# Layer 2's capacity-limited feed-forward: the gather and scatter expert stage in place of one-hot pick matmuls

### What does this kernel compute?

```python
G = max(num_tokens // MAX_GROUP_SIZE, E)          # 8
S = num_tokens // G                               # 200
C = max(int(TOP_K * CAPACITY_FACTOR * S / E), MIN_EXPERT_CAPACITY)   # 62
probs = jax.nn.softmax(logits, axis=-1)
gate, idx = jax.lax.top_k(probs, TOP_K)           # TOP_K = 2
idx_kf = jnp.swapaxes(idx, 1, 2).reshape(G, TOP_K * S)
mask = jax.nn.one_hot(idx_kf, E, dtype=jnp.int32)
prio = jnp.cumsum(mask, axis=1) * mask - 1
...
dispatch = jax.nn.one_hot(prio_se, C, dtype=x.dtype)
combine = dispatch * gate_se[..., None].astype(x.dtype)
expert_in = jnp.einsum('gsec,gsd->egcd', dispatch, xg)
h = jax.nn.relu(jnp.einsum('egcd,edf->egcf', expert_in, wi))    # 192 -> 768
expert_out = jnp.einsum('egcf,efd->egcd', h, wo)                # 768 -> 192
out = jnp.einsum('gsec,egcd->gsd', combine, expert_out)
```

### What does the change do?

`layer2_ffn` keeps its routing and its ranks. The masks of the two picks are set to zero where the rank reaches the capacity, the probabilities are multiplied with the masks that remain, and `experts` is called with them. The one-hot picking, the expert loop of its own and `add_back` are gone. `experts` now counts slots from 1, so that a dropped pair, whose slot comes out as 0, falls into no column and no lane. The weights of Layer 2 are laid out in one packed array as those of the other layers, without the columns behind the down weights.

```diff
@@ experts @@
-                                                                    bias=wt[:, v, EXTRA_AT + m:EXTRA_AT + m + 1])
+                                                                    bias=wt[:, v, EXTRA_AT + m:EXTRA_AT + m + 1] if WIDTH > EXTRA_AT else 0.0)
...
-                one(nc.vector.tensor_tensor(taken[:], taken[:], part[:], ALU.add))
+                one(nc.vector.scalar_tensor_tensor(flat(taken[:]), flat(taken[:]), 1.0, flat(part[:]), ALU.add, ALU.add))
...
-                one(nc.vector.tensor_scalar(column[:], slot[:], 1.0 / 128, 1.0 / 512 - 0.5, ALU.mult, ALU.add))
+                one(nc.vector.tensor_scalar(column[:], slot[:], 1.0 / 128, 1.0 / 512 - 0.5 - 1.0 / 128, ALU.mult, ALU.add))
...
-                    for dst_, of, n, done in ((in_column, column, NQ, column_done), (in_lane, lane, 128, lane_done)):
-                        nc.vector.tensor_tensor(dst_[:, at, :], w["count"][0:TILE, 0:n].unsqueeze(1).to_broadcast([TILE, KT, n]),
+                    for dst_, of, lo, n, done in ((in_column, column, 0, NQ, column_done), (in_lane, lane, 1, 128, lane_done)):
+                        nc.vector.tensor_tensor(dst_[:, at, :], w["count"][0:TILE, lo:lo + n].unsqueeze(1).to_broadcast([TILE, KT, n]),
...
@@ layer2_ffn @@
-            route(t, xT_tile(t, HALF), gates(t, w["L2_gate"], HALF), E, 2, masks=m, total=total, probs=prob)
...
-        add_back(t, combine, t.h, lambda b, i: given[:, b, bass.ds(i, 1), :])
+        m = [t.sbuf(f"choice{j}", size, st) for j in range(2)]
+        share = t.sbuf("share2", size, st)
+        total = t.sbuf("total", [TILE, TILES], st)
+        route(t, xT_tile(t, HALF), gates(t, w["L2_gate"], HALF), E, 2, masks=m, total=total, probs=share)
...
+            @block.vector
             def _(dve):
...
+                dve.wait_ge(ranked, 1)
+                for j in range(2):
+                    for par in range(2):
+                        nc.vector.scalar_tensor_tensor(view(m[j], par), rank(2 * j + par), CAPACITY - 0.5, view(m[j], par),
+                                                       ALU.is_lt, ALU.mult).then_inc(dropped, 1)
+                dve.wait_ge(dropped, 4)
+                nc.vector.tensor_tensor(chosen[:], m[0][:], m[1][:], ALU.add).then_inc(kept, 1)
+                dve.wait_ge(kept, 1)
+                nc.vector.tensor_tensor(share[:], share[:], chosen[:], ALU.mult)
+        experts(t, "L2", t.x, t.h, m, share, E, ACT.Relu, gated=False)
@@ layout @@
-    a["c_count"] = np.tile(np.arange(128, dtype=np.float32), (128, 1))
+    a["c_count"] = np.tile(np.arange(129, dtype=np.float32), (128, 1))
...
-    a["L2_up"] = stacked([halves(x) for x in f["L2_ffn_wi"]])
-    a["L2_down"] = stacked([rows128(x) for x in f["L2_ffn_wo"]])
+    a["L2_packed"] = stacked([expert_weights([f["L2_ffn_wi"][e]], f["L2_ffn_wo"][e]) for e in range(L2_EXPERTS)])
```

More of the change, by code:

```diff
@@ L2046, in layer2_mixer @@
     heads_attention(t, t.w["L2_qkv"], "L2_proj", t.h, unit=True)
-GROUPS2, SLOTS2, CAPACITY = 8, 64, 62
-PAIRS2 = GROUPS2 // 2
+GROUPS2, CAPACITY = 8, 62
 L2_EXPERTS = 8
@@ L2056, in layer2_ffn @@
     nc, w = t.nc, t.w
-    E, M = L2_EXPERTS, HIDDEN // 128
+    E = L2_EXPERTS
     size = [TILE, TILES, E]
@@ L2060, in layer2_ffn @@
     with ExitStack() as st:
[L2061 to L2066, removed]
-            route(t, xT_tile(t, HALF), gates(t, w["L2_gate"], HALF), E, 2, masks=m, total=total, probs=prob)
[L2069 to L2155, removed]
-                    act.sem_inc(combine_done, 2)
-                    with act.Fori(0, GROUPS2) as g:
-                        for k in range(2):
-                            act.wait_ge(filled, g + 2)
-                            act.sem_inc(t.passed, 1)
-                            nc.scalar.activation(taken[:, k, :, bass.ds(g, 1), :].rearrange("p e g c -> p e (g c)"),
-                                                 t.bank[k][0:HALF, :].rearrange("p (e c) -> p e c", e=E), ACT.Identity).then_inc(taken_done, 1)
-                        for u in range(2):
-                            act.wait_ge(turned, 2 * g + u + 3)
-                            act.sem_inc(t.passed, 1)
-                            nc.scalar.activation(combine[:, :, bass.ds(TILE * (2 * g + u), TILE)],
-                                                 t.bank[2 + u][:, 0:4 * TILE].rearrange("p (b n) -> p b n", n=TILE),
-                                                 ACT.Identity).then_inc(combine_done, 1)
@@ L2169, in layer2_ffn @@
-        given = t.sbuf("given", [128, E // 2, GROUPS2, DIM], st)
-        inner = ExitStack()
-        wu = t.sbuf("wu2", [HALF, 2, 2, HIDDEN], inner)
-        wd = t.sbuf("wd2", [128, 2, M, DIM], inner)
-        hid = t.sbuf("hid2", [128, 2, M, GROUPS2 * SLOTS2], inner)
-        loaded, used = [t.sem("loaded_even"), t.sem("loaded_odd")], [t.sem("used_even"), t.sem("used_odd")]
-        up_done, hid_done, down, given_done = t.sem("up_done"), t.sem("hid_done"), t.sem("down"), t.sem("given_done")
@@ L2176, in layer2_ffn @@
-        with t.block() as block:
-            @block.sync
-            def _(sp):
-                for v in range(2):
-                    sp.dma_start(wu[:, v], t.args["L2_up"][v]).then_inc(loaded[v], 16)
-                    sp.dma_start(wd[:, v], t.args["L2_down"][v]).then_inc(loaded[v], 16)
-                with sp.Fori(0, E // 2 - 1) as i:
-                    for v in range(2):
-                        sp.wait_ge(used[v], i + 1)
-                        at = bass.ds(2 * i + v + 2, 1)
-                        sp.dma_start(wu[:, v], t.args["L2_up"][at].rearrange("a p k m -> (a p) k m")).then_inc(loaded[v], 16)
-                        sp.dma_start(wd[:, v], t.args["L2_down"][at].rearrange("a p m d -> (a p) m d")).then_inc(loaded[v], 16)
+        m = [t.sbuf(f"choice{j}", size, st) for j in range(2)]
@@ new lines, in layer2_ffn @@
+        share = t.sbuf("share2", size, st)
+        total = t.sbuf("total", [TILE, TILES], st)
+        route(t, xT_tile(t, HALF), gates(t, w["L2_gate"], HALF), E, 2, masks=m, total=total, probs=share)
+        chosen = t.sbuf("kept2", size, st)
+        ranked, dropped, kept = t.sem("ranked"), t.sem("dropped"), t.sem("kept")
+        with t.block() as block:
+            view = lambda x, par: x[:].rearrange("p (g a) e -> p g a e", a=2)[:, :, par, :]
+            rank = lambda b: t.bank[b][0:TILE, 0:GROUPS2 * E].rearrange("p (g e) -> p g e", e=E)
@@ L2189, in _ @@
             @block.tensor
             def _(pe):
-                pe.sem_inc(down, 2 * PAIRS2)
-                with pe.Fori(0, E // 2) as i:
-                    for v in range(2):
-                        e = 2 * i + v
-                        pe.wait_ge(loaded[v], 32 * i + 32)
-                        for m_ in range(M):
-                            pe.wait_ge(hid_done, M * e + m_ + 1)
-                            for k in range(2):
-                                last = nc.tensor.matmul(t.bank[m_ % 2][:, :], wu[:, v, k, 128 * m_:128 * (m_ + 1)],
-                                                        taken[:, k, bass.ds(e, 1), :, :].rearrange("p a g c -> p (a g c)"),
-                                                        start=(k == 0), stop=(k == 1))
-                            last.then_inc(up_done, 1)
-                    for v in range(2):
-                        e = 2 * i + v
-                        pe.wait_ge(hid_done, M * e + M + 2)
-                        for p in range(PAIRS2):
-                            pe.wait_ge(given_done, GROUPS2 * e + 2 * p + 2)
-                            for m_ in range(M):
-                                last = nc.tensor.matmul(t.bank[2 + p][:, 0:DIM], hid[:, v, m_, 2 * SLOTS2 * p:2 * SLOTS2 * (p + 1)],
-                                                        wd[:, v, m_, :], start=(m_ == 0), stop=(m_ == M - 1))
-                            last.then_inc(down, 1)
-                        pe.drain().then_inc(used[v], 1)
@@ L2214, in _ @@
-            @block.scalar
-            def _(act):
-                act.sem_inc(hid_done, 2)
-                with act.Fori(0, E // 2) as i:
-                    for v in range(2):
-                        e = 2 * i + v
-                        for m_ in range(M):
-                            act.wait_ge(up_done, M * e + m_ + 1)
-                            if m_ == 0:
-                                act.wait_ge(down, PAIRS2 * e + PAIRS2)
-                            nc.scalar.activation(hid[:, v, m_, :], t.bank[m_ % 2][:, :], ACT.Relu).then_inc(hid_done, 1)
+                for j in range(2):
+                    for par in range(2):
+                        ahead = [(0, 0), (0, 1), (1, 0), (1, 1)][0:2 * j + par]
+                        terms = [(w["before"], view(m[j], par))] + [(w["all"], view(m[a], b)) for a, b in ahead]
+                        for n, (lhs, rhs) in enumerate(terms):
+                            last = nc.tensor.matmul(rank(2 * j + par), lhs[:, 0:TILE], rhs, start=(n == 0), stop=(n == len(terms) - 1))
@@ L2226, in _ @@
```

(25 more changed lines are left out.)

### Where does the old version spend its time?

The page is one execution under the profiler, slowest core; times in us unless marked ns, Lnnn a source line. Parts: engine busy times, 40 slices in busy tenths (PEclk is TensorE's granted clock), DMA queues, the critical chain, the costliest instruction groups (busy, mean ns, idle before and its releaser), DMA issues. The chain is left out here.

```text
span 2760.7 us, 45402 instructions
## 1 busy us (share of the span) xinstructions
PE 2111.9 (76%) x13260; PEld 1494.0 (54%) x13260; DVE 1301.2 (47%) x2968; ACT 895.0 (32%) x1852; POOL 729.3 (26%) x728
## 2 busy tenths in 40 slices
PE   9746777884974994977899647776579953999998
PEld 9412224573753883654467312222469843989987
DVE  4349983324554113553112679999522236222222
ACT  1247862222341332332112455554222211221111
POOL 0004540002010452000000027776023421344343
PEclk9658996785885996996899769999689965999999
DMA  7000000000003771000210000000067714777774
GB/s 210 15 0 1 0 0 1 0 0 6 1 0 87 196 205 35 1 0 0 61 58 18 0 0 1 0 0 0 23 199 217 218 30 132 214 220 223 226 202 126
DMA packets 77891, 201.83 MB, mean 73 GB/s; under 512 B 17718, under 2 KB 47289, under 8 KB 69465
## 3 DMA queue, kind: packets, MB, share of 16 engines
q1 hardware_dynamic: 52760, 169.74, 18.7%
q0 software_dynamic: 25056, 31.22, 6.9%
HBM read 179.25 MB, written 22.91 MB: 73 GB/s over the span
## 5 line engine op out<-in xcount | busy, mean ns | idle before, releaser
L1742 POOL DMA_INDIRECT sums<-yblock,put x129 | 206.0, 1597 | 422.5 <-DVE yblock L2005 316.2
L1995 DVE TENSOR_TENSOR hid<-sa,banks 128x512 f32<-128x512 f32 (+1 forms) x183 | 105.9, 579 | 353.1 <-ACT sa L1882 218.4
L1790 PE MATMUL banks<-xTblock,wt 128*128 128x256 f32 (+1 forms) x1464 | 267.9, 340 | 1.9 <-ACT xTblock L1861 1.5
L1815 PE MATMUL banks<-wt,hid 128*128 128x192 f32 x1548 | 268.5, 327 | 0.1
L1882 ACT ACTIVATE sa<-banks 128x512 f32<-128x512 f32 (+1 forms) x183 | 93.2, 509 | 488.2 <-PE banks L1801 449.0
L1815 PEld LDWEIGHTS banks<-wt,hid 128*128 128x128 f32 x1548 | 249.2, 190 | 3.8 <-DVE hid L1995 3.0
L1790 PEld LDWEIGHTS banks<-xTblock,wt 128*128 128x128 f32 x1464 | 235.4, 193 | 24.8 <-issue 1.9
L632 PE MATMUL banks<-g,consts 128*128 128x400 f32 x384 | 184.7, 571 | 60.2 <-DVE g L771 56.2
L740 POOL TENSOR_TENSOR w<-u,spreadB 128x400 f32<-128x400 f32 x192 | 192.9, 1037 | 86.9 <-ACT spreadB L711 86.9
L371 PE MATMUL banks<-consts,xs 100*96 100x100 f32 (+1 forms) x320 | 72.8, 384 | 172.4 <-DVE xs L322 132.9
L1737 POOL DMA_INDIRECT xblock<-table,take x135 | 134.5, 997 | 224.1 <-DVE put L1971 114.2
(11 more groups left out here) (397 smaller groups left out, 3767.8 us busy)
## 6 DMA issues: line engine op xcount, KB each, us to landing
wt<-L3f_packed SPq DMA_DIRECT2D x41, 1152.0 KB, 5.6
wt<-L3f_packed SPq DMA_DIRECT2D x41, 576.0 KB
wt<-L3m_packed SPq DMA_DIRECT2D x20, 1152.0 KB, 5.5
wt<-L_packed SPq DMA_DIRECT2D x20, 579.0 KB
wt<-L3m_packed SPq DMA_DIRECT2D x20, 577.0 KB
wt<-L_packed SPq DMA_DIRECT2D x20, 576.0 KB
pixels<-pixels SPq DMA_DIRECT2D x16, 375.0 KB, 4.0
wu<-L_up SPq DMA_DIRECT2D x8, 576.0 KB, 4.8
```

The source lines that it names most:

```text
L1742: nc.gpsimd.indirect_dma_start(t.sums, bass.IndirectOffsetOnAxis(put[:, q:q + 1], 0), y[:, b % 2, q - column_of_block[b], :], None, comput ...
L1790: nc.tensor.matmul(bank[:, n * j:n * (j + 1)], wt[:, v, cols(base, 2 * p + j)], xT[:, v, 0, 0:n], start=(j == 0), stop=False, skip_group_c ...
L1815: last = nc.tensor.matmul(bankY[s], hid[:, m, 128 * s:128 * (s + 1)], wt[:, v, DOWN_AT + DIM * m:DOWN_AT + DIM * (m + 1)], start=(m == 0 a ...
L1995: nc.vector.tensor_tensor(hid[:, 2 * p:2 * p + 2, 0:n], sa[:, (PAIRS * v + p) % 2, 0:2 * n].rearrange("p (m n) -> p m n", m=2), second[:, ...
```

### What were the times without the change?

| | |
|---|---|
| time, median of 3 executions | 2766.42 us (2766.56, 2759.37, 2766.42) |
| span of the profiled execution | 2760.7 us |
| TensorE (PE) busy | 2111.9 us, 76% |
| weight loads (PEld) | 1494.0 us, 54% |
| VectorE (DVE) | 1301.2 us, 47% |
| ScalarE (ACT) | 895.0 us, 32% |
| GpSimd (POOL) | 729.3 us, 26% |
| DMA | 201.83 MB, mean 73 GB/s |

### Did it help?

Change in run time: -1.7%.

The changed kernel takes 2716.90 us (median of 4; 2713.24 to 2720.98) against 2766.49 us before (median of 4; 2759.37 to 2769.67). The ratio is 0.9829, 95% interval 0.9809 to 0.9849. The profiled execution of the changed kernel took 2720.98 us, with a span of 2719.2 us.

What follows compares the result with a forecast made beforehand. TensorE was taken to set the pace, busy 220.6 of 252.3 us. Replacing 252.3 by 5.7 + 202.7 saves 43.9 us: 2766.4 - 43.9 = 2722.5, taken as 2721 us because the profiled span was 2760.7; range 2710 to 2732 us.

Steps and rivals of the forecast that it cites:

- The mechanism: Layer 2 after routing: one-hot picking, eight experts and adding back go, replaced by the stage Layer 1 calls; 43.9 us saved.
- The ranks: Before Layer 2's expert stage: they stay, 6.3 us before, 5.7 us kept after the slot sums go.
- Pricing the new stage from Layer 1: Layer 2's new stage costs what Layer 1's call takes: 29.0 us, 156.4 us of blocks, 17.3 us at the end, 202.7 us.
- the transfers to be hidden: In the blocks: weights stream at DMA share 0.69 while TensorE is busy 145.1 of 156.4 us, so transfers are hidden.
- the picking, the experts and the adding back: Layer 2 after routing: 56.3, 166.0 and 23.7 us, given as parts of TensorE's 220.6 us busy; all three removed.
- The way to the other side: Layer 2's blocks: TensorE staying at 0.50 makes 156.4 us into 307 us, kernel about 2872 us; chance of slower 0.02.

### Why was the prediction right?

Predicted were 2721 us and a saving of about 44 us; the first timing gave 2716.9 us and 49.6 us. Three timings gave ratios of 0.9829, 0.9866 and 0.9840, a mean of 0.9845 or about 43 us of 2763. The mechanism and the size were right. From its set-up on the new stage was forecast at 202.7 us, and three traces of the changed kernel have 206.3, 207.8 and 202.2 us.

**The main cause.** Layer 2 no longer picks its tokens and adds them back with matmuls and transposes. This dispatch was 80.0 us (56.3 + 23.7) on the path: the kernel before without it, its experts fed with a constant, took 78.7 us less. In its place come 46.3 us in which TensorE is nearly idle, 29.1 us of slot arithmetic and table writing and 17.2 us of last scatter and copy back. The net is 33.7 us.

**The experts themselves gained little.** Both kernels compute 4,096 slots (8 experts x 8 groups x 64 before, 12 blocks of 256 and 8 of 128 after), in 166.0 and 160.0 us (two further traces of the changed kernel had 160.7 and 155.3 us), so this part gave 5 to 11 us. The ranks went from 6.3 to 5.2 us in the windows. The stage as a whole went from 252.3 to 211.5 us.

**Pricing the new stage from Layer 1.** This was the step that carried the sum, and it held: 29.0, 156.4 and 17.3 us were read from Layer 1's call of the same stage, and Layer 2 had 29.1, 160.0 and 17.2 us. The gap of 3.6 us in the blocks is of the size of the gather waits in them, 9.3 us in Layer 1 before and 13.5 us in Layer 2 after. It holds because the number of blocks depends on tokens, picks and experts alone, not on the routing.

**The edits outside Layer 2** were taken to cost nothing. Put into the kernel before by themselves they gave a ratio of 1.0011 (0.9995 to 1.0026).

**One reason was wrong and did no harm.** I took the transfers to be hidden, since TensorE was busy 145.1 of 156.4 us in Layer 1's blocks. With Layer 2's weight loads cut to 64 columns each, the blocks fell from 160.7 to 147.1 us, TensorE's waits for gathered tokens from 13.7 to 3.2 us and the kernel by 9.7 us. TensorE did not wait for the loads, but it did wait for gathers that stood behind two scatters, which the loads slowed: the median scatter landed 5.3 us after its issue beside the full loads, 3.6 us beside the thin ones. The sum was right all the same, because Layer 1's 156.4 us had 9.3 us of such waits in it.

**One reading was off and did no harm.** The forecast called the picking, the experts and the adding back (56.3, 166.0 and 23.7 us) parts of the 220.6 us for which TensorE is busy. They are stretches of the 252.3 us of time, and TensorE is busy 43.6, 150.9 and 22.6 us of them. The sum was made with the stretches, as it should be.

**The way to the other side** was a low clock through the blocks. The set-up did run at a granted clock of 0.50, but the blocks ran at 0.96, so only the first block paid: 12.5 us from its first matmul to its first output, against 10.2 us where filler matmuls ran until its tokens were in.

**What the change left.** With Layer 2 cut into 16 blocks of 256, which the capacity allows, the blocks took 140.5 us in place of 160.0 and the kernel had a ratio of 0.9801 (0.9779 to 0.9822). With the weights loaded once per expert, the first gather released by the table alone and fillers in the set-up, it took 2693.38 us, ratio 0.9751 (0.9730 to 0.9771), against 2718.89 us for the changed kernel on the same chip.

### What carries over to other kernels?

If a stage is to be replaced by one that the kernel already runs elsewhere with the same sizes, read the price from that call in three parts, set-up, loop and end; the set-up and the end, in which the main engine idles, are what the removed work has to pay for. Compare the row counts as well: here the expert work was the same 4,096 slots before and after, and most of the gain came from the dispatch (33.7 of 40.8 us). Equal counts do not give equal times, though: the same slots took 166.0, 160.0 and 140.5 us in three arrangements. If a bound such as a capacity holds, cut the blocks by it: equal long blocks hid the gathers that mixed ones exposed.

### What did the runs show of the hardware?

- Scatters, and the gathers right behind them on the same queue, are slowed by a weight stream on another queue. With 177 GB/s moving in all the median scatter landed after 5.3 us and TensorE waited 13.7 us for eight blocks, with 57 GB/s 3.6 us and 3.2 us, at the same GpSimd work; the median gather took 2.9 us in both. A first gather that was issued 6 us earlier, into the weight loads and a copy, landed only about 3 us earlier.
- Copies from the 100-partition tiles to HBM are slow. In the changed kernel's set-up, 1275 to 1302 us in 40 slices, the two large copies move 140 to 224 GB/s at mostly six to eight tenths of the DMA engines, with the small copy of the shares between them at 22 to 98 GB/s, while the 128-partition weight loads behind them reach 300 to 416 GB/s:

```profile
DMA  6666666667788873366666689895889989997551
GB/s 184 168 173 195 208 188 165 176 184 166 142 143 117 98 57 22 74 148 183 195 209 224 212 210 249 288 327 154 259 300 300 341 341 410 416 409 319 208 113 31
```

The Trainium skill, "DMA: Bandwidth & Descriptors", section "Why a DMA increments its semaphore by 16 and not by 1", says that a transfer of 100 partitions is spread over 10 of the 16 engines. The sixes in the first half agree with it. No run here tried another shape, and the copies also go in smaller packets (256 and 768 bytes, the loads 4,608), so that the spread sets the 21.5 us of the copies is argued, not shown.
- Two waits of equal length hide each other. Taking 7 us off VectorE's chain in the set-up (21.4 to 14.5 us) left it at 29.4 us, because the copies ended at 21.5 us all the same.
- A short block costs more per slot. In the changed kernel's blocks a matmul of 256 columns takes 395 ns and one of 128 takes 275 ns, that is 1.5 and 2.1 ns a column (the first mean holds the first block at the lower clock; the median is 379 ns):

```profile
L1794 PE MATMUL banks<-xTblock,wt 128*128 128x256 f32 x144 | 34.9, 395 | 0.9 <-ACT xTblock L1858 0.9
L1794 PE MATMUL banks<-xTblock,wt 128*128 128x128 f32 x96 | 12.0, 275 | 0.0
```
